# Third layer's node work as a pipeline over chunks, with two weights multiplied together, in a four-layer graph network

## The diff under test

The chunks are written out (no loop), in reverse order, and the engines work on different ones: m, hi and the norm buffers are double, and y of even and odd chunks lies in PSUM banks 6 and 7. W2 of the third layer times the lower half of its W3 is made once on PE, in the preparation (w_fold, and the bias row b2 times it, added to a 65th row of w3_h), so that the step by w_agg and its eviction drop out. Norm and pieces of the fourth layer are computed chunk by chunk, by update2 and sources3. In the last pass the sums are added to x by pairs of blocks, and ScalarE issues a store for each pair (64 KB) as it is done.

```diff
@@ -161,7 +161,8 @@
...
         b_agg = sb("b_agg", [D + 1, D])
-        w3_h = sb("w3_h", [D, HID])
+        w3_h = sb("w3_h", [D + 1, HID])
+        w_fold = sb("w_fold", [HID, HID])
         w3_a = sb("w3_a", [D, HID])
@@ -252,8 +253,9 @@
...
         def l2_post_bufs(a):
-            return dict(m=a("m2", [PART, CH, HID]), hi=a("hi", [PART, CH, D + 1]), mT=a("mT", [PART, CH_N]),
-                        hT=a("hTi", [D + 1, CH_N]), aT=a("aT", [D, CH_N]), gT=a("gT", [PART, CH_N]))
+            return dict(m=a("m2", [PART, 2, CH, HID]), hi=a("hi", [PART, 2, CH, D + 1]), mT=a("mT", [PART, CH_N]),
+                        hT=a("hTi", [D + 1, CH_N]), gT=a("gT", [PART, CH_N]), squares=a("squares", [PART, CH, D]),
+                        spare=a("pieces_spare", [PART, CH, D]), norm=a("norm", [PART, 2, 4, CH]))
@@ -464,7 +468,7 @@
...
                 sp.dma_start(h3_table.rearrange(blocked, p=PART), h_sb[:, :, :]).then_inc(S("sum_table"), 16)
-            finish(sp)
+                finish(sp)
@@ -698,17 +702,32 @@
-            with act.Fori(0, CHUNKS) as c:
-                act.wait_ge(S("l2_mT"), c + 1)
+            def deviation3(n):
+                act.wait_ge(S("l3_variance"), n + 1)
+                nc.scalar.activation(L2P["norm"][:, n % 2, 2, :], L2P["norm"][:, n % 2, 1, :], ACT.Sqrt, bias=eps_t[:, :],
+                                     scale=1.0 / D).then_inc(S("l3_deviation"), 1)
+            for n in range(CHUNKS):
+                act.wait_ge(S("l2_mT"), n + 1)
                 nc.scalar.copy(L2P["mT"][:, :], ps[:, 0:2, :].rearrange("p b f -> p (b f)")[:, 0:CH_N])
                 nc.scalar.copy(L2P["hT"][:, :], ps[0:D + 1, 2:4, :].rearrange("p b f -> p (b f)")[:, 0:CH_N]).then_inc(S("l2_mT_out"), 1)
-                act.wait_ge(S("l2_agg"), c + 1)
-                nc.scalar.copy(L2P["aT"][:, :].rearrange("p (b f) -> p b f", b=2), ps[0:D, 4:6, 0:CH_N // 2]).then_inc(S("l2_aT"), 1)
-                act.wait_ge(S("l2_g"), c + 1)
-                nc.scalar.activation(L2P["gT"][:, :].rearrange("p (b f) -> p b f", b=2), ps[:, 6:8, 0:CH_N // 2], ACT.Relu,
+                act.wait_ge(S("l2_g"), n + 1)
+                nc.scalar.activation(L2P["gT"][:, :].rearrange("p (b f) -> p b f", b=2), ps[:, 4:6, 0:CH_N // 2], ACT.Relu,
                                      bias=b3_col[:, :]).then_inc(S("l2_gT"), 1)
-            standard_deviation("l3")
-            with act.If(bad > 0):
+                if n >= 2:
+                    deviation3(n - 2)
+            for n in range(CHUNKS - 2, CHUNKS):
+                deviation3(n)
+            with act.If(bad == 0):
+                with act.Fori(0, HALF_B - 1) as i:
+                    act.wait_ge(S("l3_x"), i + 1)
+                    nc.scalar.dma_start(out[bass.ds(i * (2 * PART), 2 * PART), :].rearrange(blocked, p=PART),
+                                        x_sb[:, bass.ds(i * 2, 2), :]).then_inc(S("out_stored"), 16)
+                act.wait_ge(S("l3_x"), HALF_B)
+                nc.scalar.dma_start(out[(BLOCKS - 2) * PART:(BLOCKS - 1) * PART, :], x_sb[:, BLOCKS - 2, :]).then_inc(S("out_stored"), 16)
+                nc.scalar.dma_start(out[(BLOCKS - 1) * PART:, :], x_sb[0:LAST_ROWS, BLOCKS - 1, :]).then_inc(S("out_stored"), 16)
+                act.wait_ge(S("out_stored"), 16 * (HALF_B + 1))
+            with act.Else():
                 sums("l3")
@@ -918,6 +938,14 @@
...
                 dve.sem_inc(S("group_rows"), 1)
+                if t == 1:
+                    dve.wait_ge(S("folded"), 1)
+                    link(vec.tensor_copy(MP["foldT"][:, :], ps[0:D, 0, 0:PART + D + 1]))
+                    dve.sem_inc(S("fold_turned"), 1)
+                if t == 2:
+                    dve.wait_ge(S("folded"), 2)
+                    vec.tensor_copy(w_fold[:, :], ps[:, 0, 0:HID])
+                    link(vec.tensor_tensor(w3_h[:, :], w3_h[:, :], ps[0:D + 1, 0, HID:2 * HID], ALU.add))
             dve.wait_ge(S("map_done"), MAP_BATCHES)
@@ -1179,28 +1207,67 @@
-            with dve.Fori(0, CHUNKS) as c:
-                g = bass.ds(c * CH, CH)
-                vec.tensor_tensor(L2P["m"][:, :, :], acc(HID)[:, g, :], broadcast(deg_inv[:, g], [PART, CH, HID]), ALU.mult)
-                vec.tensor_copy(L2P["hi"][:, :, 0:D], h_sb[:, g, :])
-                vec.tensor_copy(L2P["hi"][:, :, D:D + 1], has_edge[:, g].unsqueeze(2)).then_inc(S("l2_nodes"), 1)
-                dve.wait_ge(S("l2_out"), c + 1)
-                y = ps[:, 0, 0:CH * D].rearrange("p (g f) -> p g f", f=D)
-                vec.tensor_tensor(x_sb[:, g, :], x_sb[:, g, :], y, ALU.add).then_inc(S("l2_x"), 1)
-                dve.wait_ge(S("l2_x"), c + 1)
-            link(vec.tensor_tensor(x_sb[:, :, :], x_sb[:, :, :], b4_row[:, :].unsqueeze(1).to_broadcast([PART, BLOCKS, D]), ALU.add))
-            centred("l3")
-            link(normed(h_sb[:, :, :], 0, BLOCKS))
-            pieces_of(D, slice(0, BLOCKS), h_sb[:, :, :], squares, 1 + CHUNKS)
+            order = [slice(c * CH, (c + 1) * CH) for c in reversed(range(CHUNKS))]
+            def means2(n):
+                g = order[n]
+                if n >= 2:
+                    dve.wait_ge(S("l2_mT"), n - 1)
+                vec.tensor_tensor(L2P["m"][:, n % 2, :, :], acc(HID)[:, g, :], broadcast(deg_inv[:, g], [PART, CH, HID]), ALU.mult)
+                vec.tensor_copy(L2P["hi"][:, n % 2, :, 0:D], h_sb[:, g, :])
+                vec.tensor_copy(L2P["hi"][:, n % 2, :, D:D + 1], has_edge[:, g].unsqueeze(2)).then_inc(S("l2_nodes"), 1)
+            def update2(n):
+                g = order[n]
+                x, h, norm = x_sb[:, g, :], h_sb[:, g, :], [L2P["norm"][:, n % 2, k, :] for k in range(4)]
+                dve.wait_ge(S("l2_out"), n + 1)
+                y = ps[:, 6 + n % 2, 0:CH * D].rearrange("p (g f) -> p g f", f=D)
+                link(vec.tensor_tensor(x, x, y, ALU.add))
+                dve.sem_inc(S("l2_x"), 1)
+                link(vec.tensor_tensor(x, x, b4_row[:, :].unsqueeze(1).to_broadcast([PART, CH, D]), ALU.add))
+                link(vec.tensor_reduce(norm[0], x, AX, ALU.add))
+                link(vec.tensor_scalar(norm[0], norm[0], 1.0 / D, None, ALU.mult))
+                link(vec.tensor_tensor(h, x, broadcast(norm[0], [PART, CH, D]), ALU.subtract))
+                link(vec.tensor_tensor(L2P["squares"][:, :, :], h, h, ALU.mult))
+                link(vec.tensor_reduce(norm[1], L2P["squares"][:, :, :], AX, ALU.add))
+                dve.sem_inc(S("l3_variance"), 1)
+            def sources3(n):
+                g = order[n]
+                h, norm = h_sb[:, g, :], L2P["norm"][:, n % 2, :, :]
+                dve.wait_ge(S("l3_deviation"), n + 1)
+                link(vec.reciprocal(norm[:, 3, :], norm[:, 2, :]))
+                link(vec.scalar_tensor_tensor(h, h, 0.0, broadcast(norm[:, 3, :], [PART, CH, D]), ALU.max, ALU.mult))
+                pieces_of(D, g, h, L2P["spare"][:, :, :], 1 + CHUNKS + n)
+            for n in range(2):
+                means2(n)
+            for n in range(CHUNKS):
+                if n >= 1:
+                    update2(n - 1)
+                if n >= 2:
+                    sources3(n - 2)
+                if n + 2 < CHUNKS:
+                    means2(n + 2)
+            update2(CHUNKS - 1)
+            for n in range(CHUNKS - 2, CHUNKS):
+                sources3(n)
             dve.sem_inc(S("sum_nodes"), 1)
             with dve.If(bad == 0):
-                block_sums("l3", D)
+                with dve.Fori(0, HALF_B) as i:
+                    pair = bass.ds(i * 2, 2)
+                    for b in range(2):
+                        dve.wait_ge(S("adj_used"), i * 4 + (DENSE["l3"] * 2 * BLOCKS + 2 * b + 2))
+                        vec.tensor_reduce(L3["sums"][:, b, :], ps[:, b, 0:3 * D].rearrange("p (k f) -> p f k", k=3), AX, ALU.add
+                                          ).then_inc(S("adj_summed"), 1)
+                    dve.wait_ge(S("adj_summed"), i * 2 + (DENSE["l3"] * BLOCKS + 2))
+                    vec.tensor_tensor(x_sb[:, pair, :], x_sb[:, pair, :], L3["sums"], ALU.add).then_inc(S("l3_x"), 1)
+                    dve.wait_ge(S("l3_x"), i + 1)
             with dve.Else():
                 sums("l3", D)
-            link(vec.tensor_tensor(x_sb[:, :, :], x_sb[:, :, :], acc(D)[:, 0:BLOCKS, :], ALU.add))
-            dve.sem_inc(S("result"), 1)
+                vec.tensor_tensor(x_sb[:, :, :], x_sb[:, :, :], acc(D)[:, 0:BLOCKS, :], ALU.add).then_inc(S("l3_x"), 1)
+                dve.wait_ge(S("l3_x"), 1)
+                dve.sem_inc(S("result"), 1)
@@ -1280,6 +1347,16 @@
...
                 ins.then_inc(S("group_turned"), 1)
+                if t == 0:
+                    pe.wait_ge(S("map_done"), MAP_BATCHES)
+                    pe.wait_ge(S("weights"), 16 * (21 + SLOT))
+                    pe.sem_inc(S("pe_begun"), 1)
+                    nc.tensor.transpose(ps[0:D, 0, 0:PART], w_agg[:, :], ident[:, :])
```

(58 more changed lines are left out.)

## What the kernel has to compute

```python
# third layer (L2): message and node work
m   = relu(concat([h[src], edge_attr]) @ W1 + b1) @ W2 + b2
agg = scatter_mean(m, dst)
g   = relu(concat([h, agg]) @ W3 + b3)
x   = x + g @ W4 + b4
# fourth layer (L3)
h   = relu(layernorm(x))
x   = x + segment_sum(h[src], dst)
return x
```

## The kernel as it stood

| what | value |
|---|---|
| median of 3 runs | 12036.27 us |
| the profiled execution, its time and its span | 12033.62 us, 12031.8 us |
| first matmul of the node work | 10786.96 us |
| granted TensorE clock, share of full, 10870 to 11198 us | 0.56 |
| PE, DVE, ACT busy in that stretch of 328 us | 187.26, 85.19, 37.48 us |
| granted clock, DMA share and rate, 11276 to 11680 us | 1.00, 0.98, 386 GB/s |
| DMA share, 11700 to 12000 us | 97.2% |
| from issue to landing of one half of the ring, 11700 to 12000 us | 8.3 us |
| DVE for one chunk: m, hi, has_edge | 1.09, 0.61, 0.16 us |
| ScalarE for one chunk: mT, hT, aT, gT | 0.91, 0.90, 0.90, 1.01 us |

### Profiler output for the unedited kernel

One profiled execution on the slowest core, in us unless ns is written; L12 is line 12 of the kernel. 1 busy time (PEld: TensorE's weight loads), 2 busy tenths in 40 slices (PEclk: granted clock), 3 DMA queues, 4 the chain that ended last, 5 costly groups with the idle time before them and its releaser, 6 DMA issues.

```text
span 12031.8 us, 238110 instructions
## 1 busy us (share of the span) xinstructions
PE 8697.5 (72%) x64724; PEld 7104.8 (59%) x64725; DVE 6229.6 (52%) x12382; ACT 2707.0 (22%) x6086; POOL 6411.5 (53%) x6746
## 2 busy tenths in 40 slices
PE   5888888888888865996997555555555555556899
PEld 4555555555555545994997444444444444443899
DVE  7888888888888872002002355555555555541200
ACT  1444444444444430001000111111111111111000
POOL 3777777777777771000000477777777777760000
PEclk5777777777777877996998555555555555555899
DMA  3555555555555555992997222222222222220899
GB/s 81 164 165 169 169 164 165 169 168 164 169 169 165 166 156 214 379 379 91 385 385 279 62 65 65 65 65 65 65 65 65 65 65 65 65 54 0 319 386 352
DMA packets 834601, 1947.39 MB, mean 162 GB/s; under 512 B 268723, under 2 KB 496513, under 8 KB 759171
## 3 DMA queue, kind: packets, MB, share of 16 engines
q1 hardware_dynamic: 617746, 1614.90, 36.4%
q0 software_dynamic: 216816, 332.03, 12.8%
HBM read 1498.07 MB, written 448.01 MB: 162 GB/s over the span
## 4 chain that ended last, share of the span: by engine, by line
POOL 47%; PE 24%; issue 23%; DVE 3%; ACT 1%; DMA 1%; POOLq 1%; DVEq 0%; ACTq 0%; SPq 0%
POOL rows L494 24%; PE ps L1390 21%; POOL rows L505 20%; POOL big L532 1%; POOL near_got L490 1%; POOL xh L516 0%; PE ps L1439 0%; PE ps L1415 0%; PE ps L1500 0%; DVE big L857 0%; DMA r_table<-rst 0%; PE ps L1489 0%; PE ps L1420 0%; PE ps L1495 0%; PE ps L1496 0%
## 5 line engine op out<-in xcount | busy, mean ns | idle before, releaser
L505 POOL DMA_INDIRECT rows<-r_table,idx x3232 | 3066.2, 949 | 3122.8 <-ACT idx L552 2137.9
L494 POOL DMA_INDIRECT rows<-q_table,idx x3232 | 3058.4, 946 | 985.1 <-issue 985.1
L1390 PE MATMUL ps<-big,ring 128*128 128x192 bf16 (+1 forms) x28812 | 2467.3, 247 | 282.3 <-DMA ring<-adjacency 282.3
L1390 PEld LDWEIGHTS ps<-big,ring 128*128 128x128 bf16 x28812 | 2466.1, 98 | 283.5 <-DMA ring<-adjacency 282.9
L1451 PE MATMUL ps<-w_e,ea 32*128 32x128 f32 x6464 | 654.6, 496 | 1783.9 <-DVE act L1163 1775.5
L1460 PE MATMUL ps<-act,oh 128*128 128x128 f32 x6464 | 1676.2, 441 | 3.0 <-ACT act L690 3.0
L600 ACT CAST xh<-ps 128x784 f32 (+1 forms) x1616 | 1335.7, 827 | 1407.3 <-PE ps L1340 1351.2
L1451 PEld LDWEIGHTS ps<-w_e,ea 32*128 32x128 f32 x6464 | 416.7, 306 | 2021.9 <-DVE act L1163 2004.8
L1460 PEld LDWEIGHTS ps<-act,oh 128*128 128x128 f32 x6464 | 1438.7, 327 | 184.4 <-issue 178.7
L960 DVE TENSOR_TENSOR oh_hot<-ps,codes 128x1568 bf16<-128x1568 f32 x809 | 1425.5, 1762 | 0.0
L1097 DVE TENSOR_REDUCE big<-ps 128x192 f32 (+1 forms) x294 | 105.5, 359 | 2385.2 <-PE ps L1390 2385.2
(11 more groups left out here) (244 smaller groups left out, 5775.6 us busy)
## 6 DMA issues: line engine op xcount, KB each, us to landing
ring<-adjacency SPq DMA_DIRECT2D x588, 1568.0 KB, 8.4
adjacency<-xh SPq DMA_DIRECT2D x202, 800.0 KB
adjacency<-xh SPq DMA_DIRECT2D x202, 768.0 KB
rel_row<-step_rel SPq DMA_DIRECT2D x405, 256.0 KB
scan_table<-big SPq DMA_DIRECT2D x404, 256.0 KB
rows<-q_table,idx POOLq DMA_INDIRECT x3232
mask_row<-step_mask SPq DMA_DIRECT2D x1616, 32.0 KB
ea<-edge_attr_T SPq DMA_DIRECT2D x3232, 16.0 KB
```

The lines of the kernel that those rows point to most:

```text
L494: nc.gpsimd.indirect_dma_start(out=rows0[:, s, k, :], out_offset=None, in_=q_table, in_offset=bass.IndirectOffsetOnAxis(idx[:, s, k:k + 1] ...
L505: nc.gpsimd.indirect_dma_start(out=rows[:, s, k, 0:width], out_offset=None, in_=table, in_offset=bass.IndirectOffsetOnAxis(idx[:, s, k:k + ...
L1390: ins = mm(ps[:, k // 2, 0:3 * width], RING["adj"][:, k, h, :], t[:, source, :, :].rearrange("p k f -> p (k f)"), start=source == 0, stop= ...
```

## Timing with the edit

Run time went down by 2.3%.

The changed kernel takes 11764.91 us (median of 8 runs, 11760.0 to 11767.83); the kernel before, timed beside it, takes 12036.41 us (8 runs). The ratio is 0.9774, 95% interval 0.9763 to 0.9785: 271.5 us less. The profiled executions have spans of 11760.0 and 12031.8 us, 271.8 us apart, and the stages split that as follows.

The account below looks back on a forecast made before the run. Node-work chunks were bounded by DVE (about 9 us) and PE (12.6 us), taken as 10.3 us. Savings of 229 us there and 17 us at the end, less 6 and 2 us, made 238 us: 11798 us, range 11758 to 11848 us.

Parts of the forecast that it names:

- PE turns, multiplies and updates different chunks side by side: Third layer's node work: chunks overlap across engines, each costing 9 to 12.6 us in place of 23.8 us.
- the lower bound of the forecast: Node work: DVE's normalization, pieces and means make about 9 us a chunk, the low end of 9 to 12.6 us.
- the middle: Node work: 10.3 us taken for a chunk, between 9 and 12.6 us; 144 us for fourteen.
- The term mis-sized: Node work: PE's turns, matmuls and w4 for a chunk, together 12.6 us at the mixed clock of before.
- Fill and drain: Node work, around the fourteen chunks: 8 us to fill and 14 us to drain.
- The granted clock: Node work: PE, kept busy, should see more than the granted 0.56 of before.
- The folded weights: Node work on PE: the two agg matmul pairs and their eviction are gone from each chunk.
- The end: After the last reduction: addition and 3.1 MB store, 23.4 us, shrink to some 6 us; 17 us saved.
- contention in the last pass: Last pass: stores, about 14 us of DMA time, share it with loads; 6 us given back.
- The strongest way to the other side: Last pass: small stores delay loads, 2.6 us more in each of 98 blocks, 250 us given back; kernel takes 12048 us.
- The fold's own cost: Ahead of the node work: the folding of the weights costs 2 us.

## Looking back

### Why the prediction was right, and which of its terms were off

The prediction gave 11798 us, with 11758 to 11848 us as its range, and 0.98 for faster by over 0.2%. The kernel takes 11764.91 us, inside the range and near its lower end; 238 us were forecast as saved, and 271.5 us are. Every term that missed by over 1 us missed to the same side, so no errors cancelled.

- **The main cause: the chunks of the third layer's node work overlap.** Before, each ran its chain through DVE, PE and ScalarE alone, 23.8 us a chunk, and DVE waited 20.9 us or more of that for PE. Now PE, ScalarE and DVE work on different chunks, a chunk costs 9.49 us, and the stage from its first matmul to the first of the last pass is 149.7 us in place of 402.4, 252.7 of the 271.8 us between the two spans. With the chunks put back one after the other, and the folded weights, the norm by chunk and the stores left as changed, the kernel took 11904.32 us and the stage 297.1 us: 147 us are the overlap's alone. The other 105 us of the stage were gained without it: the serial chunk is 20.48 us in place of 23.8, and the 69.5 us row of DVE operations over all nodes, between the last chunk and the last pass, is gone, as its work lies in the chunks, beside PE's. The step "PE turns, multiplies and updates different chunks side by side" was right.
- **What sets the chunk: DVE, as the lower bound of the forecast said; the middle was too high.** The forecast priced DVE at about 9 us and PE at 12.6 us at the mixed clock of before, and took 10.3 us between them, a choice and not a reading. DVE's queue takes 9.49 us; PE takes 6.6 us once it is at full clock, as a kernel with the norm moved behind the chunks shows (a chunk every 6.61 us, PE busy 47.92 of 50 us). With one 0.66 us operation more on DVE in each chunk it became 10.15 us; with seven transposes more on PE it stayed at 9.49. The term mis-sized was PE's, by its clock: 11 of the 34 us missed (14 x 0.81).
- **Fill and drain**, the time before the first and behind the last full round, were put at 22 us. From DVE's first operation to the load for the last pass there are 144.6 us, less 14 x 9.49 that is 11.7 us: 10 us more of the miss. The remaining 2 us of this stage's miss are the first DVE operations (1.8 us, 10786.93 to 10788.77), which the forecast counted and the stage's limits leave out.
- **The granted clock.** From 10800 to 10850 us it is 0.57 in the kernel before and in the one with the chunks put back one after the other, with PE idle in every chunk; in the changed kernel it is 0.97 there and 0.83 in the next 50 us (full is 2.4 GHz, the lower level 1.2). This rise is part of what the overlap gives: in the kernel with the chunks one after the other PE's work for a chunk took 11.35 us at 0.57 to 0.60, which is 1.9 us over DVE's 9.49, so that without the rise PE would set the chunk and some 26 of the 147 us would be lost (an estimate, 14 x 1.86). Of the Trainium skill, "TensorE: Matmul & The Clock Gate", the section "A second HAM failure mode: psum-queue depth-cycling" describes a kernel whose PE idles briefly between groups of matmuls so often that its clock swings between the two levels. A swing the traces show too: with the step by w_agg put back, seven transposes took 0.99 us in one chunk and 1.76 us in the next. That idling causes it there they don't show: from 10850 to 10900 us that kernel's PE was busy 45.48 us at a clock of 0.76, while with seven transposes more in each chunk of the changed kernel it was busy 39.03 us at 0.96. What lowers the clock inside a pipeline stays open.
- **The folded weights** the forecast counted only as work that leaves PE, beside the first cause. With the w_agg step, its eviction and the second half of W3 back in the pipeline, the kernel took 11819.67 us and the stage 55.4 us more. At full clock the chunk was then 10.95 us, over DVE's 9.49, the first result came 10 us later, and PE had no slack for the times of lower clock, when one chunk took 19.56 us. I had expected of that run that PE's idle time would swallow the step; at full clock it swallowed 2.9 of the 4.3 us that the step adds to PE's round (6.6 to 10.95). The values overlap: 147 and 55 us are each measured with the other part in place, and don't add up with the rest.
- **Norm and pieces by chunk** are worth little: with them run over all nodes behind the chunks, 62 us of DVE work, the stage takes only 20.6 us more, since the chunks then fall from 9.49 to 6.6 us.
- **The end.** The output is now stored by pairs of blocks during the last pass. The forecast took 17 us off the end and gave 6 us back for contention between these stores and the loads of the last pass, which hold the DMA engines at 97 to 98%. The end is 20.5 us shorter (24.4 to 3.9 us from the start of the last reduction; the 23.4 us that the forecast gave for before count from the addition behind it), and nothing is given back: the pass's matmuls take 817.62 us with the stores in it, 817.84 before, and 818.95 us with the stores put back at the end. That step, contention in the last pass, failed: PE is busy in every us of the pass at full clock, before and after (404 of 404 us and 650 of 650), so PE sets it. With the end itself this makes 10 us of the miss. The strongest way to the other side, small stores that delay the loads by 2.6 us in each of the 98 blocks (255 us, where the forecast wrote 250), failed too: the blocks still come every 8.33 us.
- **The fold's own cost**, the multiplication of the two weights in the preparation, was put at 2 us. The first matmul of the node work starts 1.8 us later, but kernels with the very same work ahead of it start theirs between 10785.63 and 10790.41 us, so no number can be given for it from these traces.

### What to carry to other kernels

Where an engine's bracket shows a long wait for another engine in every round of a loop, the rounds can be overlapped, and the price of a round after is the busy time of the fullest engine: add that up per engine, operation by operation. PE has two prices: at full clock it was 6.6 us here, at the 0.57 to 0.60 of the kernel with the chunks one after the other 11.35 us. Once its idle time was filled it was granted 0.97 and 0.83 in place of 0.57, so the price at full clock was the better one here, where another engine sets the round. Where PE sets it, that price is only a floor, as the kernel with the w_agg step shows (10.95 us at full clock, 19.56 us at worst). Moving more work into such a pipeline pays only until that engine is full (here 21 of 62 us), and slack on the other engines is worth keeping, as it absorbs stretches of lower clock. Small stores could ride along with a pass whose DMA engines look full, since PE set the pass; the reading that tells this is PE's busy time at full clock, 404 of 404 us in the kernel before, beside the even 8.33 us of its blocks.

### What was unexpected of the hardware

A DVE cast from f32 to bf16 of all nodes, 6272 elements, takes 3.43 us, half of the 6.69 us of an addition of that size; but the cast of one chunk of 448 elements takes 0.62 us, as long as an addition of the chunk (0.625 us), in the changed kernel and casts of 448 elements in the other layers of the kernel before take the same (620 ns). A copy of 448 elements between two plain buffers takes 0.393 us. So the two casts of a chunk don't run at the double rate that the cast of all nodes has. Of the Trainium skill, "VectorE: DVE Perf Modes", the section "What auto-detection actually checks" says that an operation with a single source in SBUF takes the mode 2×_2P if the outermost non-unit dimensions of source and destination are both even or equal. The pieces lie in 7 blocks of a chunk with gaps between them and in 98 blocks of the whole. By that rule the odd 7 would be the reason, if the source's 7 blocks, which touch, count as one run. The traces agree, and so does the copy of h into hi (7 rows with a gap, 0.61 us), but no run changed the 7, so the cause isn't shown. If both casts went back to 0.393 us, a chunk would be 0.45 us shorter on the engine that sets it, an estimate of 6 us for the fourteen.
